# One block for the relation projection with the query split on ScalarE and GpSimd, and one-hot tiles kept in HBM by the first graph convolution

## The chip, the core and the metric

The kernel runs on one core of a Trainium2 chip. A core has five engines that run their own instruction streams and meet at semaphores: TensorE (PE in the profile; its weight loads are PEld), VectorE (DVE), ScalarE (ACT), GpSimd (POOL) and SyncE (SP), which here only issues DMAs. Data lie in HBM, in SBUF (128 partitions) and in PSUM. The metric is the device time of one execution in microseconds (us); lower is better.

## The reference, cut to what matters

The program is a graph network on 3125 nodes of 256 features and 50000 edges sorted by destination: two attention convolutions, a mixture of four experts whose gates come from a second graph, a relation attention, and eight dense experts. Each of the four parts is added to x. What the change touches is the two convolutions, which share one edge list, and the relation attention, which uses the same list again:

```python
def _gat_conv(x, src, dst, W, a_src, a_dst, b, heads, out_c):      # twice: 8 heads of 32, 1 head of 256
    h = (x @ W).reshape(n, heads, out_c)
    s = jnp.einsum('nhc,hc->nh', h, a_src)
    d = jnp.einsum('nhc,hc->nh', h, a_dst)
    e = jax.nn.leaky_relu(s[src] + d[dst], NEG_SLOPE)
    ...                                                             # softmax over the edges of a node, sum of h[src]
def _L1_gnn_ref(node_features, ...):                                # relation attention, H = 4, D = 64
    enh = node_features + 0.1 * query_emb[None, :]
    Q = (enh @ Wq + bq).reshape(N, H, D)
    K = (enh @ Wk + bk).reshape(N, H, D)
    V = (enh @ Wv + bv).reshape(N, H, D)
    mod_k = K[src] + 0.2 * rel_w[edge_relations][:, None, :]
    scores = jnp.einsum('ehd,ehd->eh', Q[dst], mod_k) / D ** 0.5
    ...                                                             # softmax over the edges of a node, sum of V[src]
```

## The kernel before, in words

Nodes lie in 25 tiles of 128 (the last holds 53). Edges lie in 416 chunks of 128, and four chunks make a quad, so a pass over the edges has 104 quads. The node rows that an edge needs by its source are gathered from a table in HBM by GpSimd, one indirect DMA per chunk. The node values that it needs by its destination are spread on TensorE: a one-hot matrix (lane by edge) times the three bf16 parts of the values (the parts add up to the f32 value, PARTS = 3). This one-hot matrix, `onehotT`, is made per quad: a DMA copies the quad's row of lanes (`lane_rows` in HBM) to all partitions (`lanes`), and one VectorE comparison with the partition's number gives 128x512 bf16 values.

**The convolutions** (`fused_attention`, called c1_a and c2_a, which the trace shows both as c_a) go over 13 blocks of 8 quads. GpSimd gathers all quads in order (L2505), up to 16 quads ahead. SyncE loads `lanes` four quads ahead (L2517), VectorE compares (`mark`, L2372), TensorE spreads (`expand`, L2594). When a block is gathered and spread, VectorE does its softmax, and the weighing and summing of the block runs beside the next one. In the second convolution the sorting of another graph's edges runs between the steps (`aside`).

**The relation attention** starts with three blocks in a row, and at a block's end every engine waits for all others. The first loads three small tensors (`load_weights`, L1765), the second scales them on VectorE (L2874 to L2876), the third is `turn_and_project`: VectorE takes the row statistics (L1555 on) and normalizes (L1644), TensorE turns the tiles (L1693), ScalarE copies them with the shift added (L1740), TensorE multiplies by wq and wkv (L1705), VectorE adds the biases (L1665), and SyncE writes each group of four tiles of `kv` to the gather table (L1626). A fourth block then splits the whole `query` (128x6400) into its three bf16 parts on VectorE (`split_parts`, L1175 and L1177): round, subtract, round, subtract, round.

**The scores** (`gather_scores`, r_a) go over the 104 quads with rings of four. Per quad GpSimd gathers four times 128 rows of 2 KB (L1102); it waits for the quad four before to be used, listed and spilled. SyncE writes half of the gathered rows to `spill` (L1111). ScalarE's queue loads `lanes` (L1148) and `kinds` (the relation of each edge, L1151), and issues the loads of quad q + 4 when VectorE has marked quad q. VectorE marks quad q + 2 within step q (L1031 for kinds, L1033 for the one-hot matrix), then adds, multiplies and reduces (L1052, L1059, L1067); TensorE spreads query and relation (L1131, L1135).

Of the kernel before, what the change touches and what calls it, by code (L numbers as in the profile page):

```python
# [13 lines left out]
P = 128  # L14
# [796 lines left out]
def open_graph(nc, ctx, g, typed):  # L811
# [4 lines left out]
    g.type_rows = nc.dram_tensor(f"{g.name}_type_rows", (g.chunks, P), BF16).ap() if typed else None  # L816
    g.slot_of = sb("slot_of", [1, g.chunks], I32)
# [153 lines left out]
def gather_scores(nc, c, g, name, table, spill, node_parts, NV, heads, width, store, relation=None,  # L971
# [18 lines left out]
    with ExitStack() as s:  # L990
# [8 lines left out]
        lanes = sb("lanes", [P, RING, K, P], BF16)  # L999
        onehotT = sb("onehotT", [P, 2, K, P], BF16)  # L1000
# [17 lines left out]
        with nc.Block() as block:  # L1018
            @block.vector
            def _(v):  # L1020
# [100 lines left out]
            def _(pe):  # L1121
                registers = TileRegisters(nc, mybir.EngineType.PE, g)

                def expand(q, h):
# [3 lines left out]
                    for k in range(K):  # L1128
                        n, i = k // per_bank, k % per_bank
                        for part in range(PARTS):  # L1130
                            last = nc.tensor.matmul(psE[:, h, n, i * NV:(i + 1) * NV], onehotT[:, h, k, :],  # L1131
# [7 lines left out]
                def body(q, b):  # L1139
                    expand(q, b % 2)  # L1140
# [4 lines left out]
            def _(act):  # L1145
                def name_edges(q, b):

                    act.dma_start(lanes[:, b, :, :], g.lane_rows[bass.ds(q * K, K), :].unsqueeze(0)  # L1148
                                  .broadcast_to([P, K, P])).then_inc(named[b], 16)
# [7 lines left out]
                def body(q, b):  # L1157
# [4 lines left out]
                    if not (isinstance(q, int) and q + RING >= quads):  # L1162
                        act.wait_ge(ready, q + 1)
# [1111 lines left out]
def fused_attention(nc, c, g, name, table, node_parts, heads, width, agg, tables, beside=None, aside=None):  # L2275
# [24 lines left out]
    with ExitStack() as s:  # L2300
# [10 lines left out]
        lanes = sb("lanes", [P, MARKS, K, P], BF16)  # L2311
# [51 lines left out]
        with nc.Block() as block:  # L2363
            @block.vector
            def _(v):
# [3 lines left out]
                def mark(q):  # L2369
                    v.wait_ge(named[q % MARKS], 16 * (q // MARKS + 1))  # L2370
# [140 lines left out]
            def _(sp):  # L2511
                aside_steps = Beside(aside.sync(sp)) if aside is not None else None
                for q in range(quads):
                    if aside is not None:
                        aside.resume_due(aside_steps, q - MARKS)
                    wait_after(sp, marked, q + 1 - MARKS)
# [3 lines left out]
                    for spot in (*range(BQ - 1, BQ + GAPS),) if i == 0 else (i - 1,):  # L2520
                        for p in pieces(k - (i == 0), spot):
                            beside.sync(sp, p)
                if aside is not None:
# [140 lines left out]
def graph_attention(nc, c, g, name, x, norm, W, att_src, att_dst, bias, heads, scratch, out, h_rows, again=None,  # L2664
                    kept_xT=None, more_loads=(), beside=None, normed=None, aside=None, load_beside=None):
# [8 lines left out]
    with ExitStack() as s:  # L2674
# [48 lines left out]
        fused_attention(nc, c, g, f"{name}_a", table, node_parts, H, HC, agg, tables, beside=beside, aside=aside)  # L2723
# [109 lines left out]

def relation_attention(nc, c, g, w, xs, scratch):
# [3 lines left out]
    with ExitStack() as s:  # L2838
# [16 lines left out]
        prep = sem("prep")  # L2855
        split = sem("split")
        with ExitStack() as q:
            query = q.enter_context(nc.sbuf_tensor("r_query", [P, NT, D], F32))
            with ExitStack() as t:
                xT = t.enter_context(nc.sbuf_tensor("r_xT", [P, KD, NP], F32))  # L2860
                wq = t.enter_context(nc.sbuf_tensor("r_wq", [P, KD, D], F32))
                bq = t.enter_context(nc.sbuf_tensor("r_bq", [P, D], F32))
                wkv = t.enter_context(nc.sbuf_tensor("r_wkv", [P, KD, 2 * D], F32))
                bkv = t.enter_context(nc.sbuf_tensor("r_bkv", [P, 2 * D], F32))
                kv = t.enter_context(nc.sbuf_tensor("r_kv", [P, NT, 2 * D], F32))
                load_weights(nc, "r_w", [
# [496 lines left out]
```

## Time and profile before

| | |
|---|---|
| median of 3 runs | 3796.68 us (3790.2 to 3797.73) |
| the profiled execution | 3803.26 us, of which the span of the profile is 3801.1 us |
| busy share of the span | PE 66%, DVE 63%, POOL 48%, PEld 42%, ACT 29% |
| granted TensorE clock, mean | 0.781 |

The span is the time from the first to the last recorded instruction. No engine is busy all through: the program is a row of stages that follow one another, each with its own slowest engine, so a time saved counts only where that engine works or waits.

### The profile page before, as it was taken

To read this page: it belongs to the slowest core of one execution; us is meant where nothing else is said; L and a number is where in the kernel's file an instruction comes from. 1 tells how busy PE (TensorE), PEld (TensorE's weight loads), DVE (VectorE), ACT (ScalarE), POOL (GpSimd) and SP (SyncE) were. 2 spreads that over 40 slices of the span, in tenths; PEclk is the share of its full clock that TensorE was granted. 3 is DMA by queue.
4 is the path that set the end of the run, shared out by engine and by line. 5 is a ranking of instruction groups with operands and counts; after the bars stand their busy time and mean duration, and the time that the engine had idled before them with its cause. 6 is when DMAs were issued, how large, how long until landed. Compare 5 with 4: busy or idle time off the path is not lost. (4 is left out here: it accounts for less than half of the span.)

```text
span 3801.1 us, 48491 instructions
## 1 busy us (share of the span) xinstructions
PE 2515.3 (66%) x11025; PEld 1601.4 (42%) x11026; DVE 2379.4 (63%) x6409; ACT 1117.8 (29%) x2852; POOL 1827.5 (48%) x1895
## 2 busy tenths in 40 slices
PE   0456655434656651799867748887818853999998
PEld 0333433223434431466645423333316642656556
DVE  5467877757767657244436588887869988233333
ACT  0233443223544541355532100000014430332333
POOL 1277777347777743677700047777718952000000
PEclk9777887766877885899968855555559986799999
DMA  2555455225445533222501269999927741200000
GB/s 81 118 128 133 128 132 132 35 67 133 131 121 126 135 70 97 34 35 31 59 23 46 85 205 347 347 349 329 328 90 214 217 128 47 32 1 0 0 0 34
DMA packets 360103, 451.31 MB, mean 119 GB/s; under 512 B 97168, under 2 KB 299942, under 8 KB 359806
## 3 DMA queue, kind: packets, MB, share of 16 engines
q0 software_dynamic: 82944, 223.79, 22.4%
q1 hardware_dynamic: 250552, 201.93, 18.1%
q10 hardware_dynamic: 26438, 23.66, 2.0%
q8 instruction: 66, 1.08, 0.1%
q14 instruction: 103, 0.84, 0.1%
HBM read 370.35 MB, written 78.88 MB: 118 GB/s over the span
## 5 line engine op out<-in xcount | busy, mean ns | idle before, releaser
L2505 POOL DMA_INDIRECT c_a_rows<-table,g_src_col x832 | 809.9, 973 | 353.2 <-issue 238.5
L1102 POOL DMA_INDIRECT r_a_rows<-table,r_a_slot x416 | 395.7, 951 | 463.9 <-DVE r_a_slot L1023 327.9
L2612 PE MATMUL c_a_psA<-c_a_rows,c_a_onehot 128*128 128x273 f32 (+1 forms) x1664 | 525.2, 454 | 86.1 <-ACT c_a_rows L2547 59.3
L1131 PE MATMUL r_a_psE<-r_query_parts,r_a_onehotT 128*128 x1248 | 342.0, 413 | 149.5 <-DVE r_store L1067 103.0
L2394 DVE TENSOR_TENSOR c_agg<-c_agg,c_a_psA 128x273 f32 (+1 forms) x832 | 356.0, 428 | 104.4 <-PE c_a_psA L2612 69.7
L2612 PEld LDWEIGHTS c_a_psA<-c_a_rows,c_a_onehot 128*128 128x128 f32 x1664 | 326.3, 216 | 207.3 <-ACT c_a_rows L2547 108.5
L2537 ACT ACTIVATE c_a_onehot<-iota,g_lane_col 128x128 f32<-128x128 f32 x832 | 265.7, 390 | 307.9 <-PE c_a_psA L2612 283.0
L2505 POOL DMA_INDIRECT t_a_rows<-table,g_src_col x288 | 272.5, 946 | 143.9 <-issue 83.9
L3183 DVE SCALAR_TENSOR_TENSOR xs<-l_e_psY,l_gate,xs 128x256 f32 (+1 forms) x200 | 83.5, 478 | 345.7 <-PE l_e_psY L3123 345.4
L1414 POOL TENSOR_TENSOR r_c_rows<-r_c_rows,r_store 128x256 f32<-128x256 f32 x312 | 233.5, 778 | 106.2 <-DMA r_c_rows<-spill 104.5
L3144 ACT ACTIVATE l_e_hidden<-l_e_psH,l_bias,l_scale 128x512 f32<-128x512 f32 (+1 forms) x224 | 162.7, 731 | 359.4 <-PE l_e_psH L3111 359.0
L1480 PE MATMUL r_c_psA<-r_c_rows,r_c_onehot 128*128 128x261 f32 x832 | 212.1, 398 | 64.7 <-DVE r_c_onehot L1491 28.0
L1131 PEld LDWEIGHTS r_a_psE<-r_query_parts,r_a_onehotT 128*128 128x128 bf16 x1248 | 121.5, 120 | 218.5 <-issue 165.7
L1480 PEld LDWEIGHTS r_c_psA<-r_c_rows,r_c_onehot 128*128 128x128 f32 x832 | 151.2, 191 | 125.5 <-DVE r_agg L1504 76.7
L3111 PE MATMUL l_e_psH<-l_xT,l_w 128*128 (+2 forms) x448 | 182.6, 553 | 7.6 <-PEq L3257 7.4
L3111 PE MATMUL l_e_psH<-l_e_hidden,l_w 128*128 128x512 f32 (+1 forms) x448 | 181.1, 547 | 0.0
L1356 ACT ACTIVATE r_b_val<-r_b_ps 104x512 f32<-104x512 f32 x4 | 2.4, 597 | 607.2 <-PE r_b_ps L1316 607.2
L3123 PE MATMUL l_e_psY<-l_wo,l_e_hidden 128*128 128x256 f32 x800 | 180.7, 380 | 0.0
L2594 PE MATMUL c_a_psE<-c_node_parts,c_a_onehotT 128*128 x832 | 96.0, 187 | 120.8 <-DVE c_a_onehotT L2372 118.9
L2384 DVE TENSOR_TENSOR c_a_rows<-c_a_rows 128x256 f32<-128x256 f32 x416 | 170.5, 420 | 3.4 <-ACT c_a_rows L2570 3.4
L1504 DVE TENSOR_TENSOR r_agg<-r_agg,r_c_psA 128x261 f32 x416 | 158.7, 421 | 14.7 <-PE r_c_psA L1480 11.8
L3123 PEld LDWEIGHTS l_e_psY<-l_wo,l_e_hidden 128*128 128x128 f32 x800 | 151.8, 190 | 37.9 <-issue 10.3
(608 smaller groups left out, 4492.6 us busy)
## 6 DMA issues: line engine op xcount, KB each, us to landing
spill<-r_a_rows SPq DMA_DIRECT2D x104, 512.0 KB
r_c_rows<-spill SPq DMA_DIRECT2D x104, 512.0 KB, 4.9
c_a_lanes<-g_lane_rows SPq DMA_DIRECT2D x208, 128.0 KB, 3.3
c_a_rows<-table,g_src_col POOLq DMA_INDIRECT x832
r_a_lanes<-g_lane_rows ACTq DMA_DIRECT2D x104, 128.0 KB
t_a_lanes<-g_lane_rows SPq DMA_DIRECT2D x72, 128.0 KB
r_a_kinds<-g_type_rows ACTq DMA_DIRECT2D x104, 64.0 KB
r_a_rows<-table,r_a_slot POOLq DMA_INDIRECT x416
```

The lines of the kernel that those rows point to most:

```text
L1102: nc.gpsimd.indirect_dma_start(out=rows[:, b, k, :], out_offset=None, in_=table[:, :], in_offset=bass.IndirectOffsetOnAxis(ap=slot[:, b, k ...
L1131: last = nc.tensor.matmul(psE[:, h, n, i * NV:(i + 1) * NV], onehotT[:, h, k, :], nodes_flat[:, bass.ds(tiles[k] * (PARTS * NV) + part * N ...
L1414: last = nc.gpsimd.tensor_tensor(per_head, per_head, store_flat[:, bass.ds((q * K + k) * W, heads)].unsqueeze(2) .broadcast_to([P, heads, ...
L1480: nc.tensor.matmul(ps[:, (K * b + k) % BANKS, 0:AW], onehot[:, b, k, :], weighted, start=True, stop=True).then_inc(summed, 1)
L2384: nc.vector.tensor_tensor(per_head, per_head, mine[:, width:width + H].unsqueeze(2) .broadcast_to([P, H, width // H]), ALU.mult).then_inc( ...
L2394: nc.vector.tensor_tensor(place, place, psA[:, n % BANKS, 0:RW], ALU.add).then_inc(added, 1)
L2505: nc.gpsimd.indirect_dma_start(out=rows[:, q % RQ, k, 0:width + H], out_offset=None, in_=table[:, :], in_offset=bass.IndirectOffsetOnAxis( ...
L2537: nc.scalar.activation(onehot[:, q % RING, k, :], c.iota[:, :], ACT.Abs, bias=g.lane[:, chunk:chunk + 1], scale=-1.0).then_inc(measured, 1)
L2612: nc.tensor.matmul(psA[:, n % BANKS, 0:RW], onehot[:, q % RING, k, :], rows[:, q % RQ, k, :], start=True, stop=True).then_inc(summed, 1)
L3111: last = nc.tensor.matmul(psA[:, banks[layer] + m, 0:tiles * P], weights[:, e, k, m * P:(m + 1) * P], src, start=(k == 0), stop=(k == inpu ...
L3123: last = nc.tensor.matmul(psB[:, e % 2, t // 2, (t % 2) * D:(t % 2 + 1) * D], bufs[-1][:, e % 2, k, t * P:(t + 1) * P], last_w[:, e, k, :] ...
L3144: nc.scalar.activation(bufs[layer][:, e % 2, m, 0:tiles * P], psA[:, banks[layer] + m, 0:tiles * P], func, bias=bias[:, e, m:m + 1], scale ...
```

## The change: what it does

It has two parts.

**Relation projection.** `load_weights`, the scaling block, `turn_and_project` and the splitting block become one block, `project_relation`. SyncE loads all small tensors and weights there; VectorE starts with the row statistics, scales `shift` after them, and does the scaling and splitting of `relation` (64x64) at the end. `query` and `kv` are no longer kept whole, but in two buffers of a group each. As soon as VectorE has taken a group's query, ScalarE rounds it to a part (L2990 of after) and GpSimd subtracts that part (L3005 of after), in turns: three roundings and two subtractions per group, for seven groups.

**One-hot tiles.** In the first convolution (`marks="store"`) SyncE also writes each quad's `onehotT` to a new HBM tensor, `marks`, and VectorE's `mark` waits for the write of four quads before. The second convolution (`marks="load"`) and the scores load `onehotT` from there in place of `lanes`, so their comparisons (L2372 there, L1033) are gone. In the second convolution SyncE's load waits for TensorE's spread of four quads before. In the scores ScalarE's loads for quad q + 4 now wait until TensorE has spread quad q (`spread`) instead of until VectorE has marked it (`ready`).

The core of the diff:

```diff
@@ gather_scores
-        lanes = sb("lanes", [P, RING, K, P], BF16)
-        onehotT = sb("onehotT", [P, 2, K, P], BF16)
+        onehotT = sb("onehotT", [P, RING, K, P], BF16)
...
-                    if R:
-                        nc.vector.tensor_scalar(kindT[:, h, :, :], kinds[:, b, :, :], c.number[0:R, :], None,
-                                                ALU.is_equal)
-                    nc.vector.tensor_scalar(onehotT[:, h, :, :], lanes[:, b, :, :], c.number[:, :], None,
+                    nc.vector.tensor_scalar(kindT[:, h, :, :], kinds[:, b, :, :], c.number[0:R, :], None,
                                             ALU.is_equal).then_inc(ready, 1)
...
-                    act.dma_start(lanes[:, b, :, :], g.lane_rows[bass.ds(q * K, K), :].unsqueeze(0)
-                                  .broadcast_to([P, K, P])).then_inc(named[b], 16)
+                    act.dma_start(onehotT[:, b, :, :].rearrange("p k l -> p (k l)"),
+                                  g.marks[bass.ds(q, 1), :, :].rearrange("a p l -> (a p) l")).then_inc(named[b], 16)
...
-                        act.wait_ge(ready, q + 1)
+                        act.wait_ge(spread, q + 1)
                         name_edges(q + RING, b)
@@ fused_attention
                 def mark(q):
+                    if marks == "load":
+                        return
+                    if marks == "store":
+                        wait_after(v, kept_marks[q % MARKS], 16 * (q // MARKS))
                     v.wait_ge(named[q % MARKS], 16 * (q // MARKS + 1))
...
+                def store_marks(q):
+                    sp.wait_ge(marked, q + 1)
+                    sp.dma_start(g.marks[q, :, :], onehotT[:, q % MARKS, :, :].rearrange("p k l -> p (k l)")
+                                 ).then_inc(kept_marks[q % MARKS], 16)
...
+                    if marks == "load":
+                        wait_after(sp, spread, q + 1 - MARKS)
+                        sp.dma_start(onehotT[:, q % MARKS, :, :].rearrange("p k l -> p (k l)"), g.marks[q, :, :]
+                                     ).then_inc(named[q % MARKS], 16)
+                        continue
+                    if marks == "store" and q >= MARKS:
+                        store_marks(q - MARKS)
                     wait_after(sp, marked, q + 1 - MARKS)
...
-                    pe.wait_ge(marked, q + 1)
+                    if marks == "load":
+                        pe.wait_ge(named[q % MARKS], 16 * (q // MARKS + 1))
+                    else:
+                        pe.wait_ge(marked, q + 1)
@@ project_relation (new; TensorE's turn and project are as in turn_and_project)
+            def take(i):
+                t0, n = groups[i]
+                for k in range(n):
+                    v.wait_ge(made, 2 * (t0 + k) + 1)
+                    if k == 0:
+                        wait_after(v, rounded, PARTS * (i - 1))
+                    nc.vector.tensor_tensor(query[:, i % 2, k, :], psP[:, 2 * (t0 + k) % 4, 0:D], bq[:, :],
+                                            ALU.add).then_inc(taken, 1)
...
+            def round_parts(i):
+                t0, n = groups[i]
+                act.wait_ge(taken, 2 * (t0 + n) - 1)
+                for part in range(PARTS):
+                    wait_after(act, reduced, 0 if part == 0 else (PARTS - 1) * i + part)
+                    nc.scalar.activation(query_parts[:, t0:t0 + n, part, :], query[:, i % 2, 0:n, :],
+                                         ACT.Copy).then_inc(rounded, 1)
+
+            copy(0)
+            copy(1)
+            for i in range(len(groups)):
+                if i + 2 < len(groups):
+                    copy(i + 2)
+                round_parts(i)
...
+            for i, (t0, n) in enumerate(groups):
+                for part in range(PARTS - 1):
+                    pool.wait_ge(rounded, PARTS * i + part + 1)
+                    nc.gpsimd.tensor_tensor(query[:, i % 2, 0:n, :], query[:, i % 2, 0:n, :],
+                                            query_parts[:, t0:t0 + n, part, :], ALU.subtract).then_inc(reduced, 1)
@@ relation_attention
-                load_weights(nc, "r_w", [
...
-                turn_and_project(nc, c, "r_n", xs, xT, True, normed=normed, shift=shift, loads=[
...
-                    split_parts(step, query[:, :, :], [query_parts[:, :, k, :] for k in range(PARTS)], query[:, :, :])
...
+                project_relation(nc, c, t, g, w, xs, normed, relation, relation_parts, resets, shift, query_parts, table)
@@ two_convolutions
-                    w["L0_gnn_att_src1"], w["L0_gnn_att_dst1"], w["L0_gnn_b1"], 8, scratch, relu, xs, load_beside=load_beside)
+                    w["L0_gnn_att_src1"], w["L0_gnn_att_dst1"], w["L0_gnn_b1"], 8, scratch, relu, xs, load_beside=load_beside, marks="store")
...
-                    aside=aside)
+                    aside=aside, marks="load")
```

How the instructions stand in a row, at the places that matter. An UNCONDITIONAL_BRANCH in these rows is where a block ends or begins. First VectorE at the start of the relation attention, just behind the last sum of the experts; before:

```order
L3183 SCALAR_TENSOR_TENSOR xs<-f_e_psY,f_gate,xs 128x256
L3094 UNCONDITIONAL_BRANCH
L2871 UNCONDITIONAL_BRANCH
L2874 TENSOR_SCALAR r_shift<-r_shift 128x2
L2875 TENSOR_SCALAR r_relation<-r_relation 64x64
L2876 TENSOR_SCALAR r_is_last<-r_resets 104x512
L2870 UNCONDITIONAL_BRANCH
L1635 UNCONDITIONAL_BRANCH
L1555 BN_STATS r_n_stats<-xs 128x6 x25
```

and of the change:

```order
L3328 SCALAR_TENSOR_TENSOR xs<-f_e_psY,f_gate,xs 128x256
L3239 UNCONDITIONAL_BRANCH
L2901 UNCONDITIONAL_BRANCH
L1553 BN_STATS r_n_stats<-xs 128x6 x25
L1556 BN_AGGR r_n_moments<-r_n_stats 128x2 x25
```

The three scalings have gone from between the experts and the statistics. Next VectorE from the last projected tile to the first list of the scores (`r_a_slot`, which starts the gathers); before:

```order
L1665 TENSOR_TENSOR r_kv<-r_n_psP,r_bkv 128x512
L1612 UNCONDITIONAL_BRANCH
L2884 UNCONDITIONAL_BRANCH
L1175 CAST r_query_parts<-r_query 128x25x256
L1177 TENSOR_TENSOR r_query<-r_query,r_query_parts 128x6400
L1175 CAST r_query_parts<-r_query 128x25x256
L1177 TENSOR_TENSOR r_query<-r_query,r_query_parts 128x6400
L1175 CAST r_query_parts<-r_query 128x25x256
...
L2883 UNCONDITIONAL_BRANCH
L1019 UNCONDITIONAL_BRANCH
L1023 COPY r_a_slot<-g1_src_col 128x4 x4
```

and of the change:

```order
L2922 TENSOR_TENSOR r_kv<-r_n_psP,r_bkv 128x512
L2935 TENSOR_SCALAR r_relation<-r_relation 64x64
L2936 TENSOR_SCALAR r_is_last<-r_resets 104x512
L1173 CAST r_relation_parts<-r_relation 64x64
L1175 TENSOR_TENSOR r_relation<-r_relation,r_relation_parts 64x64
...
L2885 UNCONDITIONAL_BRANCH
L1019 UNCONDITIONAL_BRANCH
L1023 COPY r_a_slot<-g1_src_col 128x4 x4
```

The five instructions over the whole query have left VectorE, and a block's end with them. Last ScalarE in the relation projection, up to the first load of the scores; before:

```order
L1549 ACTIVATE r_n_rstd<-r_n_moments 128x25
L1740 ACTIVATE r_xT<-r_n_psX,r_shift 128x512 x12
L1740 ACTIVATE r_xT<-r_n_psX,r_shift 128x128 x2
L1612 UNCONDITIONAL_BRANCH
L1144 UNCONDITIONAL_BRANCH
L1148 DMA r_a_lanes<-g1_lane_rows 128x512
```

and of the change:

```order
L2982 ACTIVATE r_xT<-r_n_psX,r_shift 128x512 x6
L2990 ACTIVATE r_query_parts<-r_query 128x4x256 x3
L2982 ACTIVATE r_xT<-r_n_psX,r_shift 128x512 x2
L2990 ACTIVATE r_query_parts<-r_query 128x4x256 x3
...
L2982 ACTIVATE r_xT<-r_n_psX,r_shift 128x128 x2
L2990 ACTIVATE r_query_parts<-r_query 128x4x256 x6
L2990 ACTIVATE r_query_parts<-r_query 128x256 x3
L2885 UNCONDITIONAL_BRANCH
L1142 UNCONDITIONAL_BRANCH
L1146 DMA r_a_onehotT<-g1_marks 128x512
```

Between the copies of two groups now stand three roundings, and each of the last two waits for a subtraction on GpSimd; behind the last copy stand nine.

## Rows read from the trace of the kernel before

**Rows 1.** The chain that ended last, shares of the span by engine, from the page:

```profile
PE 14%; DVE 0%; ACT 0%; issue 0%; DVEq 0%; ACTq 0%
```

**Rows 2.** Busy time by stretch: first and second convolution, projection, scores:

```profile
core 0: us, PE busy (x) PEld busy (x) DVE busy (x) ACT busy (x) POOL busy (x), PEclk, DMA share, GB/s
158.70:693.10 534.40, 304.10 (x1292) 199.39 (x1292) 394.02 (x1102) 203.94 (x536) 407.67 (x416) 0.77 0.52 131
843.60:1382.80 539.20, 308.70 (x1311) 201.81 (x1311) 377.71 (x1266) 277.00 (x727) 409.91 (x424) 0.78 0.52 129
...
2107.90:2180.90 73.00, 72.19 (x250) 45.12 (x250) 34.34 (x71) 8.44 (x14) 0.00 (x0) 0.97 0.21 81
...
2220.50:2763.00 542.50, 433.38 (x2496) 197.08 (x2496) 438.60 (x924) 0.00 (x0) 395.71 (x416) 0.50 1.00 336
```

**Rows 3.** Timeline, start of the relation attention: start us, length us, engine, line:

```profile
2087.38 0.37 SPq L1765 DMA_DIRECT2D r_shift<-in_L_gnn_query_emb  x1
...
2094.58 8.27 DVE L1555 BATCH_NORM_STATS2 r_n_stats<-xs 128x6 f32<-128x256 f32 x25 [0.53 <-PEq L2870]
...
2106.43 3.97 DVE L1644 TENSOR_SCALAR r_normed<-xs,r_n_moments,r_n_rstd 128x256 f32<-128x256 f32 x12
```

**Rows 4.** Timeline, ScalarE in the projection, two groups in a row and the last copies:

```profile
2122.67 1.26 ACT L1740 ACTIVATE r_xT<-r_n_psX,r_shift 128x512 f32<-128x512 f32 x2 [10.39 <-PE r_n_psX L1693]
...
2133.86 1.26 ACT L1740 ACTIVATE r_xT<-r_n_psX,r_shift 128x512 f32<-128x512 f32 x2 [9.93 <-PE r_n_psX L1693]
...
2167.12 0.62 ACT L1740 ACTIVATE r_xT<-r_n_psX,r_shift 128x128 f32<-128x128 f32 x2 [9.60 <-PE r_n_psX L1693]
```

**Rows 5.** Timeline, end of the projection, the splitting and the first list of the scores:

```profile
2175.84 0.42 DVE L1665 TENSOR_TENSOR r_query<-r_n_psP,r_bq 128x256 f32<-128x256 f32 x1 [0.17 <-PE r_n_psP L1705]
...
2180.13 0.69 DVE L1665 TENSOR_TENSOR r_kv<-r_n_psP,r_bkv 128x512 f32<-128x512 f32 x1 [1.29 <-PE r_n_psP L1705]
2183.64 6.82 DVE L1175 CAST r_query_parts<-r_query 128x6400 bf16<-128x6400 f32 x1 [2.82 <-PEq L1612]
...
2218.86 0.18 DVE L1175 CAST r_relation_parts<-r_relation 64x64 bf16<-64x64 f32 x1
...
2219.60 0.38 DVE L1023 COPY r_a_slot<-g_src_col 128x4 int32<-128x4 int32 x4 [0.55 <-PEq L2883]
```

**Rows 6.** Groups by shape, ScalarE, 256 and 2048 elements: busy, mean ns | idle before:

```profile
L1745 ACT ACTIVATE xs<-c_h_psP 128x256 f32<-128x256 f32 x50 | 19.2, 383 | 29.3 <-PE c_h_psP L1705 29.3
...
L1360 ACT ACTIVATE r_b_val<-r_b_val 104x2048 f32<-104x2048 f32 x1 | 1.9, 1909 | 36.6 <-DVE r_b_val L1298 36.6
```

**Rows 7.** Groups by shape, GpSimd's elementwise work:

```profile
L1414 POOL TENSOR_TENSOR r_c_rows<-r_c_rows,r_store 128x256 f32<-128x256 f32 x312 | 233.5, 778 | 106.2 <-DMA r_c_rows<-spill 104.5
...
L2741 POOL TENSOR_TENSOR c_agg<-c_agg,c_share 128x1280 f32<-128x1280 f32 x2 | 15.1, 7574 | 0.0
...
L2745 POOL TENSOR_TENSOR xs<-xs,c_bias_row 128x1280 f32<-128x1280 f32 x2 | 5.9, 2942 | 0.2
```

**Rows 8.** Groups by shape, GpSimd's gathers: busy, mean ns | idle before, by releaser:

```profile
L2505 POOL DMA_INDIRECT c_a_rows<-table,g_src_col x832 | 809.9, 973 | 353.2 <-issue 238.5 <-POOLq L2714 100.0 <-PE c_a_psA L2612 14.6
L1102 POOL DMA_INDIRECT r_a_rows<-table,r_a_slot x416 | 395.7, 951 | 463.9 <-DVE r_a_slot L1023 327.9 <-issue 114.0 <-DMA spill<-r_a_rows 17.0
L2505 POOL DMA_INDIRECT t_a_rows<-table,g_src_col x288 | 272.5, 946 | 143.9 <-issue 83.9 <-POOLq L2714 56.4 <-PE t_a_psA L2612 3.7
```

**Rows 9.** The scores' one-hot comparison: ns min/median/max, first and last start:

```profile
L1033 DVE TENSOR_SCALAR r_a_onehotT<-r_a_lanes,number x104: 328/339/572, 2224.0 to 2754.7; 128x512 bf16<-128x512 bf16 x104
```

**Rows 10.** Issuing the scores' kinds loads on ScalarE's queue: ns min/median/max:

```profile
L1151 ACTq DMA_DIRECT2D r_a_kinds<-g_type_rows x104: 472/1004/1404, 2220.0 to 2731.9; - x104
```

**Rows 11.** A load of 512 KB in the stage behind, from issue to landing (us):

```profile
r_c_rows<-spill SPq DMA_DIRECT2D x104, 512.0 KB, 4.9
```

**Rows 12.** Waits, first convolution, 150 to 720 us: total us, times, longest us:

```profile
DVE c_a_z L2408 <- DMA c_a_rows<-table,g_src_col: 90.1, 13, 25.2
```

More of the change, by code:

```diff
@@ L816, in open_graph @@
     g.type_rows = nc.dram_tensor(f"{g.name}_type_rows", (g.chunks, P), BF16).ap() if typed else None
+    g.marks = nc.dram_tensor(f"{g.name}_marks", (g.chunks // QUAD, P, QUAD * P), BF16).ap() if typed else None
     g.slot_of = sb("slot_of", [1, g.chunks], I32)
@@ L1122, in _, with expand @@
                 registers = TileRegisters(nc, mybir.EngineType.PE, g)
-                def expand(q, h):
+                def expand(q, b):
+                    h = b % 2
                     tiles = registers.of(q, h)
@@ L1130, in expand @@
                         for part in range(PARTS):
-                            last = nc.tensor.matmul(psE[:, h, n, i * NV:(i + 1) * NV], onehotT[:, h, k, :],
+                            last = nc.tensor.matmul(psE[:, h, n, i * NV:(i + 1) * NV], onehotT[:, b, k, :],
                                                     nodes_flat[:, bass.ds(tiles[k] * (PARTS * NV) + part * NV, NV)],
@@ L1139, in body @@
                 def body(q, b):
-                    expand(q, b % 2)
+                    expand(q, b)
                 ring_loop(pe, quads, body)
@@ L2272, in loads, with fused_attention @@
         return made
-def fused_attention(nc, c, g, name, table, node_parts, heads, width, agg, tables, beside=None, aside=None):
+def fused_attention(nc, c, g, name, table, node_parts, heads, width, agg, tables, beside=None, aside=None, marks=None):
     H, K, BC, NB = heads, QUAD, g.block, g.blocks
@@ L2310, in fused_attention @@
         rows = sb("rows", [P, RQ, K, RW])
-        lanes = sb("lanes", [P, MARKS, K, P], BF16)
+        lanes = sb("lanes", [P, MARKS, K, P], BF16) if marks != "load" else None
+        kept_marks = [sem(f"kept_marks{b}") for b in range(MARKS)]
         onehotT = sb("onehotT", [P, MARKS, K, P], BF16)
@@ L2522, in _ @@
                             beside.sync(sp, p)
+                if marks == "store":
+                    for q in range(quads - MARKS, quads):
+                        store_marks(q)
+                    for b in range(MARKS):
+                        sp.wait_ge(kept_marks[b], 16 * (quads // MARKS))
                 if aside is not None:
@@ L2664, in graph_attention @@
 def graph_attention(nc, c, g, name, x, norm, W, att_src, att_dst, bias, heads, scratch, out, h_rows, again=None,
-                    kept_xT=None, more_loads=(), beside=None, normed=None, aside=None, load_beside=None):
+                    kept_xT=None, more_loads=(), beside=None, normed=None, aside=None, load_beside=None, marks=None):
     HC = W.shape[1]
@@ L2722, in graph_attention @@
         agg = sb("agg", [P, g.slots, AW])
-        fused_attention(nc, c, g, f"{name}_a", table, node_parts, H, HC, agg, tables, beside=beside, aside=aside)
+        fused_attention(nc, c, g, f"{name}_a", table, node_parts, H, HC, agg, tables, beside=beside, aside=aside, marks=marks)
         share = sb("share", [P, g.slots, H])
@@ L2854, in relation_attention @@
         g.is_last = sb("is_last", [g.cp, 4, P])
[L2855 to L2856 removed]
         with ExitStack() as q:
[L2858 removed]
+            query_parts = q.enter_context(nc.sbuf_tensor("r_query_parts", [P, NT, PARTS, D], BF16))
             with ExitStack() as t:
[L2860 to L2865, printed above, removed]
[L2866 to L2888 removed]
```

129 lines of the change are left out of this document (109 added, 20 removed).

## The prediction

> **What bounds the kernel now.** I read the page first. Its chain that ended last [rows 1] covers 14% of the span, the dense experts at the end, which the change leaves alone, so the answer has to come from the stages themselves. The table by stretch [rows 2] gives those that the change touches. In both convolutions GpSimd issues gathers nearly all the time. The groups of gathers [rows 8] show why: a gather takes 0.95 to 0.97 us, the gap named "issue" behind it adds some 0.3 us, and all real waits together are small (14.6 us for TensorE over 832 gathers). In the scores the same holds: 395.7 us busy and 114.0 us of issue gaps make 509.7 us of the 542.5 us; 17.0 us are waits for spilled rows, and 463.9 - 327.9 - 114.0 - 17.0 = 5.0 us are other waits (the 327.9 us lie ahead of the stage). The DMA share there is 1.00. VectorE, with 438.6 us, and TensorE, with 433.4 us, are busy, but neither paces the stage. In the projection TensorE is busy 72.2 of 73.0 us at a granted clock of 0.97, and GpSimd does nothing. Around the projection the timeline [rows 3, 5] shows two stretches with nothing beside them: 7.2 us from the first small load (2087.38) to the statistics (2094.58), and 38.8 us from the end of the last bias (2180.82) to the first list of the scores (2219.60), of which five passes over the query take 6.82 us each.
>
> **The head of the projection.** The statistics are now the first work of the one block, so they can start where the first load was issued, 7.2 us earlier. Behind them stands one small scaling of `shift`, priced at 0.2 us by the 64x64 operation that takes 0.18 us [rows 5]. The nine loads have the 11.85 us of the statistics as cover (2094.58 to 2106.43); before, three of them were issued and landed within the 7.2 us. Without that cover their issue and landing would stand on the path, some 7 us, and the gain would be gone. Gain: 7.0 us.
>
> **The end of the projection.** The splitting goes to ScalarE and GpSimd. TensorE's work per group does not change, and the copies of two groups in a row start 11.19 us apart [rows 4]. In that period ScalarE has to do the two copies (1.26 us) and a chain of three roundings and two subtractions. A rounding of 1024 elements is not in the trace; from 383 ns for 256 and 1909 ns for 2048 [rows 6] it is 1.04 us (an estimate on the line between them). A subtraction of 1024 elements on GpSimd is not there either: by the bias row, 2942 ns for 1280, it is 2.35 us; by the other row of 1280, 7574 ns, 6.06 us [rows 7]. A handover between engines I take as 0.17 us, the idle time before a bias operation that waits for TensorE [rows 5], five times. The chain is then 3 x 1.04 + 2 x 2.35 + 5 x 0.17 = 8.7 us, and with the copies 9.9 us, less than 11.19 us: ScalarE keeps up, its copies come in time, and the loop stays TensorE's.
>
> I take 2.35 us because the third row, 778 ns for 256 in the mean of 312, gives 3.0 ns an element with the fixed cost of each instruction in it, nearer to 2.3 than to 5.9, and because VectorE is busy for only 34.3 of the 73.0 us [rows 2], in small operations. The Trainium skill, "SBUF — State Buffer", section "Who interferes with whom", says that a VectorE instruction with two SBUF inputs makes a GpSimd instruction that reads SBUF wait, and one with a single SBUF input outside the two-port modes does not. The bias operations read PSUM and one SBUF row, so by that rule the low price holds; no run here shows these two side by side.
>
> Now the end itself, on the clock of the profile of before. The last copies end at 2167.74, so the chain of the fifth full group runs from there to 2176.4. The query of the sixth is taken at 2176.26 [rows 5], so its chain runs to 2185.1. The last group has one tile: 3 x 0.38 + 2 x 0.78 + 0.85 = 3.6 us, to 2188.7. VectorE's small work on `relation` and the last write of `kv` lie beside it (before, that write and the block's end took 2.82 us behind 2180.82). From the block's end to the first list it was 0.56 us (2219.04 to 2219.60), so the list starts at 2189.2 instead of 2219.60. Gain: 30.4 us. What is late next is this ScalarE and GpSimd chain, 7.9 us behind TensorE.
>
> **The scores.** 104 comparisons of 0.339 us [rows 9] leave VectorE, 35 us. GpSimd paces the stage, and it waits for VectorE hardly at all, so these 35 us are not a gain. What can come of them lies between 0 and the 22.0 us of waits of GpSimd. I take 2 us: the mean gather here is 951 ns, against 946 ns in the stage of the small graph [rows 8], and 416 x 5 ns is 2.1 us, the price of what disturbs GpSimd. The load of `marks` has the bytes of the load that it replaces (128 KB a quad), so the full DMA share speaks neither way.
>
> **The convolutions.** The second loses 104 comparisons of about that length, 9% of VectorE's 377.7 us. Its gathers are at most 416 x 27 ns = 11.2 us longer than 946 ns each; 9% of that is 1 us, which I take, between 0 and 11.2. The first gains 104 writes of 128 KB on SyncE's queue, and `mark` waits for the write of four quads before. I cost it at nothing: DMA share 0.52, and VectorE waits 90.1 us for gathers, 6.9 us in each of 13 blocks [rows 12], which covers one late write of the 4.9 us that a load of four times the size takes [rows 11]. Without that cover it would be 13 x 4.9 = 64 us.
>
> **Sum.** 7.0 + 30.4 + 2 + 1 = 40.4 us. Against the profiled execution's 3803.26 us that is 3762.9 us. That execution is 6.6 us above the median of the runs, 3796.68 us, so the forecast is 3796.7 - 40.4 = 3756 us, 1.1% faster. A difference of 0.2%, 7.6 us, is about what a measurement can tell from none.
>
> **Rivals.** *GpSimd's pace takes the gain back (the slower side).* With 6.06 us a subtraction, a chain is 16.1 us and ScalarE's row of chains and copies paces the projection: from 2123.93 six chains, the remaining copies (4.4 us) and a last chain of 5.0 us end at 2229.9, the list starts 10.8 us later than before, and with the head's 7.0 us the net is 4 us slower: 3798 us with the other terms. It decides from 5.75 us a subtraction, 5.6 ns an element, and one row of 1280 has 5.9 [rows 7]. Against it: the other rows. A milder form, 3.0 ns, gives about 4 us less: 3760 us.
>
> *Late one-hot loads in the scores.* The lead falls from four quads to two, 10.4 us at 542.5/104 = 5.2 us a quad. Issuing takes 1.0 us for kinds [rows 10] and some 0.3 us for the other, and a load of 4.9 us [rows 11] leaves 4 us. VectorE's step of 3.9 us (438.6/104 less the comparison) also has 1.3 us of slack per quad. It costs only from a flight of about 10.4 us on; at 10.7 us it would be 104 x 0.3 = 31 us: 3787 us. For it speaks the DMA share of 1.00.
>
> *The comparisons held GpSimd back.* If each removed comparison had blocked GpSimd for its length, 208 x 0.339 = 70 us would come back and the time be 3689 us; but the whole excess of gathers over 946 ns is 2.1 us in the scores and 11.2 us in the second convolution, so at most 3746 us. The Trainium skill, "SBUF — State Buffer", section "SBUF: two separate sides", has this as a rule: a VectorE operation in a two-port mode keeps GpSimd from writing its descriptors. The gathers' durations bear it out here only to that small extent.
>
> *The writes delay the first convolution*, by a few us per block beyond its cover: up to 3770 us.
>
> *The one-hot part does nothing*, since GpSimd paces all three stages: 3759 us, which I count with the forecast.
>
> **How the numbers follow.** Forecast (3748 to 3766 us) 0.72; GpSimd's pace 0.10, of it 0.04 at the full price; late loads 0.07; comparisons 0.06; writes 0.05. The range 3743 to 3774 us leaves out the full price, most of the late loads, and part of the writes, and its low end is the cap of the comparisons less the noise of 3 us between runs. Faster by over 0.2%: 0.94; within: 0.03; slower: 0.03.
>
> **What would show it.** The statistics start with the first load; three roundings and two subtractions per group with copies still 11.2 us apart; a subtraction of 2.3 to 3.1 us; the list about 8 us behind the last `kv`; the scores still some 540 us, GpSimd's gathers 1.2 us apart; the first convolution as long as before. The forecast is wrong if subtractions take over 4 us, if VectorE waits for kinds or one-hot loads, or if the scores become shorter by more than 10 us.

## The result

The changed kernel takes 3752.56 us, the median of 5 runs (3750.09 to 3755.09), against 3797.09 us (3790.2 to 3797.73) of the kernel before on the same chip: ratio 0.9881, 95% interval 0.9868 to 0.9894, 1.2% faster. Forecast were 3756 us and a range of 3743 to 3774 us. The profiled execution took 3750.18 us, 53.1 us less than the one of before, of which about 9 us are chance: that one lay 6.2 us above the median of its runs, this one 2.4 us below.

The table by stretch, first and second convolution, projection, scores, to be read against [rows 2]:

```profile
core 0: us, PE busy (x) PEld busy (x) DVE busy (x) ACT busy (x) POOL busy (x), PEclk, DMA share, GB/s
158.90:694.60 535.70, 305.16 (x1292) 200.45 (x1292) 394.21 (x1102) 203.94 (x536) 408.98 (x416) 0.77 0.61 156
847.20:1384.60 537.40, 298.56 (x1311) 194.45 (x1311) 350.74 (x1162) 277.29 (x727) 408.21 (x424) 0.78 0.51 129
2105.30:2178.60 73.30, 72.47 (x250) 45.21 (x250) 34.43 (x72) 25.85 (x31) 23.61 (x12) 0.97 0.21 81
2185.70:2713.50 527.80, 432.95 (x2496) 196.69 (x2496) 411.70 (x819) 0.00 (x0) 394.09 (x416) 0.50 1.01 345
```

The convolutions and the projection are as long as before within 2 us; in the projection ScalarE and GpSimd now work 24 to 26 us beside a TensorE that loses nothing. The gains lie around the projection, and, more than I had put there, in the scores. The timeline of its head and of its end, against [rows 3, 5]:

```profile
2087.98 0.48 DVE L3328 SCALAR_TENSOR_TENSOR xs<-f_e_psY,f_gate,xs 128x256 f32<-128x256 f32 x1 [0.72 <-PE f_e_psY L3268]
2091.92 0.37 SPq L2889 DMA_DIRECT2D r_shift<-in_L_gnn_query_emb  x1
2091.97 8.26 DVE L1553 BATCH_NORM_STATS2 r_n_stats<-xs 128x6 f32<-128x256 f32 x25 [3.51 <-PEq L3462]
...
2173.99 1.06 ACT L2990 ACTIVATE r_query_parts<-r_query 128x1024 bf16<-128x1024 f32 x1 [1.01 <-DVE r_query L2917]
2175.13 2.13 POOL L3005 TENSOR_TENSOR r_query<-r_query,r_query_parts 128x1024 f32<-128x1024 f32 x1 [3.23 <-ACT r_query_parts L2990]
...
2177.29 1.06 ACT L2990 ACTIVATE r_query_parts<-r_query 128x1024 bf16<-128x1024 f32 x1 [2.24 <-POOL r_query L3005]
2177.83 0.69 DVE L2922 TENSOR_TENSOR r_kv<-r_n_psP,r_bkv 128x512 f32<-128x512 f32 x1 [1.29 <-PE r_n_psP L2960]
2178.42 2.17 POOL L3005 TENSOR_TENSOR r_query<-r_query,r_query_parts 128x1024 f32<-128x1024 f32 x1 [1.17 <-ACT r_query_parts L2990]
...
2183.96 0.42 ACT L2990 ACTIVATE r_query_parts<-r_query 128x256 bf16<-128x256 f32 x1 [0.78 <-POOL r_query L3005]
...
2184.68 0.38 DVE L1023 COPY r_a_slot<-g_src_col 128x4 int32<-128x4 int32 x4 [2.76 <-PEq L2885]
...
2185.65 0.95 POOL L1099 DMA_INDIRECT r_a_rows<-table,r_a_slot  x1 [1.72 <-DVE r_a_slot L1023]
```

The statistics start with the first load. Behind the last `kv` bias (to 2178.52) the chain ends at 2184.38, 5.9 us later, and the list is made at 2184.68. The gathers, grouped by shape, against [rows 8], and what GpSimd waited for in the scores:

```profile
L2508 POOL DMA_INDIRECT c_a_rows<-table,g_src_col x832 | 809.5, 973 | 353.4 <-issue 236.8 <-POOLq L2737 100.2 <-PE c_a_psA L2635 16.5
L1099 POOL DMA_INDIRECT r_a_rows<-table,r_a_slot x416 | 394.1, 947 | 128.4 <-issue 101.1 <-DMA spill<-r_a_rows 13.1 <-DVE r_store L1064 9.8
...
L3005 POOL TENSOR_TENSOR r_query<-r_query,r_query_parts 128x1024 f32<-128x1024 f32 x12 | 25.6, 2134 | 258.1 <-ACT r_query_parts L2990 258.1
```

From the first gather to the last the scores took 2185.7 to 2705.6 us, 519.9 us, where before they took 2220.6 to 2755.0, 534.4 us. How that can be, the timeline of GpSimd shows. Before, one place out of some 40:

```profile
2319.61 0.94 POOL L1102 DMA_INDIRECT r_a_rows<-table,r_a_slot  x1 [0.30 <-issue]
2320.86 0.94 POOL L1102 DMA_INDIRECT r_a_rows<-table,r_a_slot  x1 [0.30 <-issue]
2323.50 0.94 POOL L1102 DMA_INDIRECT r_a_rows<-table,r_a_slot  x1 [1.70 <-DMA spill<-r_a_rows]
```

and the changed kernel, as it goes nearly everywhere:

```profile
2306.05 0.94 POOL L1099 DMA_INDIRECT r_a_rows<-table,r_a_slot  x1 [0.30 <-issue]
2307.30 0.95 POOL L1099 DMA_INDIRECT r_a_rows<-table,r_a_slot  x1 [0.30 <-DMA spill<-r_a_rows]
2308.55 0.94 POOL L1099 DMA_INDIRECT r_a_rows<-table,r_a_slot  x1 [0.30 <-issue]
```

Undisturbed, gathers start 1.25 us apart, and a gap of 0.30 us is no wait, whatever releaser stands beside it. So the floor is 415 x 1.25 = 518.75 us, and I call what lies above it the **excess**: 15.7 us before, 1.2 us now.

### The profile page after: what moved, and what is told of

It reads as the page before. It is cut to its first block and busy times, and to the rows that moved or that the text cites. A ratio compares the mean times of both kernels' runs of the same rounds, so it can differ in the third digit from the quotient of the medians.

```text
span 3748.3 us, 48394 instructions
## 1 busy us (share of the span) xinstructions
PE 2506.3 (67%) x11025; PEld 1592.6 (42%) x11026; DVE 2290.9 (61%) x6196; ACT 1137.8 (30%) x2873; POOL 1851.3 (49%) x1909
## 5 line engine op out<-in xcount | busy, mean ns | idle before, releaser
L3268 PEld LDWEIGHTS l_e_psY<-l_wo,l_e_hidden 128*128 128x128 f32 x800 | 151.4, 190 | 38.3 <-issue 10.3
L916 PE MATMUL t_a_beside_psY<-f_w,t_a_beside_hidden 128*128 128x256 f32 x640 | 152.7, 389 | 9.1 <-ACT t_a_beside_hidden L925 9.1
```

What stands on the lines that cost most here:

```text
L3268: last = nc.tensor.matmul(psB[:, e % 2, t // 2, (t % 2) * D:(t % 2 + 1) * D], bufs[-1][:, e % 2, k, t * P:(t + 1) * P], last_w[:, e, k, :] ...
```

## The experiments

**Which part made the scores shorter.** Four kernels first. The scores alone as before (e1):

```diff
-act.dma_start(onehotT[:, b, :, :].rearrange("p k l -> p (k l)"), g.marks[...])
+act.dma_start(lanes[:, b, :, :], g.lane_rows[...].broadcast_to([P, K, P]))    # compared on VectorE
-act.wait_ge(spread, q + 1)
+act.wait_ge(ready, q + 1)
```

> The changed kernel with the scores alone as before (lanes loaded and compared on VectorE, loads released by `ready`). From first to last gather the scores took 534.4 us before and 519.9 us in the changed kernel. If something in the one-hot part made them shorter, they take about 534 us again and the time is 3752.6 + 14.5 = 3767 us, 0.792% below before. If those 14.5 us were only a difference between two executions, the stage stays at 520 to 527 us and the time at 3753 to 3758 us.

The same, but loaded from the kept tiles (e2):

```diff
-act.dma_start(lanes[:, b, :, :], g.lane_rows[...].broadcast_to([P, K, P]))
+act.dma_start(lanes[:, b, :, :].rearrange("p k l -> p (k l)"), g.marks[...])
-nc.vector.tensor_scalar(onehotT[:, h, :, :], lanes[:, b, :, :], c.number[:, :], None, ALU.is_equal)
+nc.vector.tensor_scalar(onehotT[:, h, :, :], lanes[:, b, :, :], 1.0, None, ALU.is_equal)
```

> The scores load the kept one-hot tile of each quad (128 KB in one piece from HBM) into `lanes`, and VectorE still makes onehotT from it with a comparison of the same size (equal to 1.0), released by `ready` as before. Only the source of the load differs from before. If the source (one row of 1 KB read by 128 partitions, against 128 rows) cost the transfers 14.5 us, the stage takes 520 us and the time is 3753 us. If VectorE's comparisons or the later release of the loads decide, it takes 534 us and the time is 3767 us.

The first of the two with the later release (e3):

```diff
-act.wait_ge(ready, q + 1)
+act.wait_ge(spread, q + 1)
```

> The scores as before (lanes and comparison), but the loads of quad q + 4 released when TensorE has spread quad q, as in the changed kernel. If the release decides (loads spread out differently between the gathers), the stage takes 520 us and the time is 3753 us; if the comparisons or the source decide, 534 us and 3767 us; if two quads of lead are too few for the loads, VectorE waits for them and the stage is longer than 534 us.

And the projection alone, the scores too as before (e4):

```diff
-                    scratch, relu, xs, load_beside=load_beside, marks="store")
+                    scratch, relu, xs, load_beside=load_beside)
-                    aside=aside, marks="load")
+                    aside=aside)
```

> The new projection block alone: no one-hot tile is kept or loaded, both convolutions and the scores as before. My terms for the head (7.0 us) and the tail (30.4 us) give 3797.1 - 37.4 = 3759.7 us; by the two traces (7.2 + 32.5 - 0.3 = 39.4 us) 3757.7 us. If the projection gains less than the traces say and the one-hot part the rest, 3765 us or more. The convolutions' cost of the one-hot part (writes in the first, none in the second) is this run's convolutions against those of the changed kernel: 0 to 2 us by the forecast, 4 us in the first by the traces.

Then the changed kernel again (e5), and with a comparison in the old one's place (e6):

> The changed kernel a second time. Its gathers in the scores were 1.25 us apart from the first to the last (415 x 1.25 = 518.8 us of the 519.9 us), 1.2 us in excess, where the variants that load lanes had 11 to 16 us in excess, in some 35 to 40 places, and the one that compares the kept tiles 6.3 us. If that is a property of the change, the excess is again under 3 us; if it is chance, it lies anywhere up to 12 us. Time 3752 us.

```diff
+nc.vector.tensor_scalar(compared[:, h, :, :], onehotT[:, b, :, :], 1.0, None, ALU.is_equal)
...                                   # `compared` is a tile that nothing reads
```

> The changed kernel with one more VectorE comparison of 128x512 bf16 per quad in the scores, of the loaded onehotT into a tile that nothing reads, in the place of the removed one. If VectorE's relief took away the gathers' excess (by 104 x 0.34 us less work ahead of the sums that free the buffers, or by holding GpSimd back less), the excess is again 6 us or more and the time about 3758 us. If the source of the load did it, the excess stays near 1 us and the time at 3753 us.

and at last the changed kernel with one more load per quad, from either source (e11, e12):

```diff
+act.wait_ge(more[b], ...)    # the load of four quads before
+act.dma_start(extra[:, b, :, :]..., g.marks[...])                                  # or
+act.dma_start(extra[:, b, :, :], g.lane_rows[...].broadcast_to([P, K, P]))
```

> The changed kernel with one more load of 128 KB per quad in the scores, again the quad's kept tile, into a buffer that nothing reads and that holds up neither VectorE nor TensorE. At 520 us the stage would have to move 378 GB/s. If GpSimd's 1.25 us a gather alone paces the stage, it stays at 520 to 522 us; if the transfers are at their limit (353 GB/s in the changed kernel's stage), 195.7 MB take 554 us.

> The same with one more load of the quad's row of lanes spread to all partitions (also 128 KB written, from 1 KB in HBM), with no comparison. If only the bytes count, the stage is as long as with one more kept tile, within 3 us. If the row that all partitions read is the slower source, as the 6 to 7 us between the two sources say, it is at least 6 us longer than that.

Measured (the scores from the start of the first gather to that of the last, in the profiled execution; the time with its ratio to before on the same chip):

| kernel | source, release, comparison | scores us | excess us | time us | ratio (interval) |
|---|---|---|---|---|---|
| before | lanes, early, yes | 534.4 | 15.7 | 3797.1 | |
| e4 | the same | 529.9 | 11.2 | 3754.7 | 0.9886 (0.9869 to 0.9903) |
| e1 | the same | 530.9 | 12.2 | 3759.4 | 0.9896 (0.9879 to 0.9913) |
| e3 | lanes, late, yes | 543.3 | 24.5 | 3769.4 | 0.9932 (0.9917 to 0.9946) |
| e2 | marks, early, yes | 525.1 | 6.3 | 3751.2 | 0.9873 (0.9854 to 0.9892) |
| e6 | marks, late, yes | 524.6 | 5.8 | 3751.6 | 0.9888 (0.987 to 0.9905) |
| changed | marks, late, no | 519.9 | 1.2 | 3752.6 | 0.9881 (0.9868 to 0.9894) |
| e5 | the same | 521.2 | 2.4 | 3749.1 | 0.9884 (0.9867 to 0.9902) |
| e11 | the same, one more marks | 523.7 | 5.0 | 3753.5 | one run |
| e12 | the same, one more lanes | 542.7 | 24.0 | 3762.3 | one run |

Five kernels with neither `lanes` nor one-hot comparison nor extra load in the scores (the changed one, e5, and e7 to e9 below) have between 1.2 and 3.3 us in excess, 2.0 in the mean; four with lanes released early (the fourth is e10, below) 10.1 to 15.7, mean 12.3; two with marks and a comparison 5.8 and 6.3, mean 6.0. These do not overlap, though each number is that of a single profile and a group spreads by up to 6 us. So the source of the load gives about 12.3 - 6.0 = 6.3 us, the missing comparison about 6.0 - 2.0 = 4 us, and the release nothing with marks (6.3 against 5.8) but 12 us to the worse with lanes. (The comparison with 1.0 in e2 and e6 takes 0.28 us, the one that it stands for 0.34 us.)

Where the two effects sit, the timelines of the scores show, the same way in all fourteen profiles. The comparison makes gathers longer. Where the one-hot comparison runs, 14 to 22 of the 416 gathers take over 1.00 us (up to 1.33 us), and 3 to 10 where it does not. Each of these 178 gathers, counted over all profiles, has a VectorE comparison running beside it (where the one-hot comparison is gone, it is that of the kinds, which stays), while of all gathers only 90 to 140 in a profile have one. One place in e6:

```profile
2336.11 0.34 DVE L1031 TENSOR_SCALAR r_a_kindT<-r_a_kinds,number 64x512 bf16<-64x512 bf16 x1
2336.17 1.30 POOL L1102 DMA_INDIRECT r_a_rows<-table,r_a_slot  x1 [0.30 <-issue]
...
2336.36 0.28 DVE L1033 TENSOR_SCALAR r_a_compared<-r_a_onehotT 128x512 bf16<-128x512 bf16 x1
```

The lanes make gaps longer: 9 to 31 gaps of over 0.40 us where `lanes` are loaded in the scores, 0 to 5 where they are not.

e11 and e12 show the source by itself: they move the same 390055 packets and 478.59 MB in the whole execution. GpSimd's waits (total us, times, longest us) in e11,

```profile
POOL r_a_rows L1101 <- issue: 112.3, 357, 2.0
POOL r_a_rows L1101 <- DMA spill<-r_a_rows: 15.3, 50, 0.3
```

and in e12:

```profile
POOL r_a_rows L1101 <- issue: 116.1, 346, 2.9
POOL r_a_rows L1101 <- DMA spill<-r_a_rows: 29.1, 55, 3.2
```

The same 128 KB cost 3 us as kept tiles and 22 us as a row that all partitions read. Of the gaps of over 0.40 us in e12, 8 end with a spilled row (12.3 us above the usual 0.30 us) and 15 are named "issue" (10.6 us), so for about half of the loss the profile names no releaser. In the first convolution's loads and the second's, at a DMA share of 0.61 and 0.51, the same direction is seen in the time to landing (last column), in the changed kernel:

```profile
c_a_lanes<-g_lane_rows SPq DMA_DIRECT2D x104, 128.0 KB, 3.8
...
g_marks<-c_a_onehotT SPq DMA_DIRECT2D x104, 128.0 KB, 3.7
c_a_onehotT<-g_marks SPq DMA_DIRECT2D x104, 128.0 KB, 2.5
```

Part of that difference are the writes beside the first: in the kernel before and in e4, which write no tiles, `lanes` land in 3.3 us. Why such a read is slower no run shows. My theory of bytes alone (554 us for e11, from 353 GB/s as the limit) fell too: the stage moved 371 GB/s in e11.

In e3 the landing of `lanes` is 5.0 and of a spill 8.9 us (6.4 in the changed kernel), and single gaps are long:

```profile
2484.58 0.95 POOL L1103 DMA_INDIRECT r_a_rows<-table,r_a_slot  x1 [0.30 <-issue]
2489.48 0.94 POOL L1103 DMA_INDIRECT r_a_rows<-table,r_a_slot  x1 [3.96 <-DMA spill<-r_a_rows]
```

The late release is that of my rival of the late loads, but the price is 12 us in place of 31, and the mechanism another: VectorE waits for the loads as in the kernel before (by the profiles twice, 5.6 us in both), and what has grown are the gaps before gathers. With the other source the late release costs nothing.

**GpSimd's pace.** Every subtraction twice (e7):

```diff
+nc.gpsimd.tensor_tensor(twice[:, 0:n, :], query[:, i % 2, 0:n, :], query_parts[:, t0:t0 + n, part, :], ALU.subtract)
 nc.gpsimd.tensor_tensor(query[:, i % 2, 0:n, :], query[:, i % 2, 0:n, :], ...
```

> The changed kernel with every subtraction on GpSimd made twice (the first into a tile that nothing reads): 4.3 us in place of 2.13 us for 1024 elements. By my step on ScalarE's row a chain is then 12.0 us and with the copies 13.3 us, over the 11.19 us of a group, so ScalarE's row paces: from 2121.5 us six chains (72.0), the copies between them (4.4) and a last chain of 4.2 end at 2202.1 in place of 2184.4 us: 17.7 us later, 3770 us. If GpSimd's work stays hidden behind TensorE and only the end grows, it is 2 x 2.13 + 2 x 0.67 = 5.6 us: 3758 us.

3767.4 us, ratio 0.9927 (0.991 to 0.9944), 18.3 us more than e5 on the same chip. From the statistics to the first gather it is 109.2 us (2093.7 to 2202.9), in the changed kernel 93.7: 15.5 us more. ScalarE's row in e7:

```profile
2149.01 1.05 ACT L2991 ACTIVATE r_query_parts<-r_query 128x1024 bf16<-128x1024 f32 x1
2154.39 1.06 ACT L2991 ACTIVATE r_query_parts<-r_query 128x1024 bf16<-128x1024 f32 x1 [4.33 <-POOL r_query L3008]
2159.82 1.06 ACT L2991 ACTIVATE r_query_parts<-r_query 128x1024 bf16<-128x1024 f32 x1 [4.37 <-POOL r_query L3008]
2160.78 1.25 ACT L2983 ACTIVATE r_xT<-r_n_psX,r_shift 128x512 f32<-128x512 f32 x2
2161.92 1.05 ACT L2991 ACTIVATE r_query_parts<-r_query 128x1024 bf16<-128x1024 f32 x1
```

The copy follows the third rounding with no idle time, and the next chain starts 12.9 us after the last: ScalarE's row paces, not TensorE. The step by which that rival was priced is shown.

**The cover of the head.** VectorE waits for the small tables first (e8):

```diff
+v.wait_ge(tables_loaded, 16 * 3)
 row_statistics(nc, v, step, x, stats, moments, rstd, asked, rooted)
```

> The changed kernel with VectorE waiting for the three small tables ahead of the row statistics, so that the statistics no longer cover the nine loads. The last load is issued at 2096.5 us, 4.5 us behind the start of the statistics, and a small load takes about 3 us to land: if the cover is what the head's gain rests on, the statistics start about 7.5 us later and the time is 3760 us; if the loads' landing lay on the path anyway further down, 3753 us.

3759.1 us, ratio 0.9912 (0.9895 to 0.9928), 9.9 us more than e5. Its statistics wait for the last load:

```profile
2096.74 8.27 DVE L1553 BATCH_NORM_STATS2 r_n_stats<-xs 128x6 f32<-128x256 f32 x25 [13.46 <-DMA r_resets<-g_reset_rows]
```

13.46 us idle in place of 3.51: the cover hides 9.95 us, and the time grows by as much, within its interval of 6 us.

**The tail on VectorE.** The chain behind the last `kv` made shorter (e9):

```diff
...
+reduce(len(groups) - 2, 0)          # VectorE subtracts for the sixth group
+take(len(groups) - 1)
+reduce(len(groups) - 2, 1)
...
+split_parts(step, last, ...)        # and splits the last group alone
...                                  # the small work on `relation` moves to the third group
```

> The changed kernel with the end of the projection rearranged: VectorE subtracts for the sixth group (1.09 us in place of 2.13 us, from 6.82 us for 6400 elements) and splits the last, one-tile group alone; the small work on `relation` moves to the third group. If the chain of roundings and subtractions is what ends last, as I said, the end of the last rounding comes from 2184.4 to about 2181.7 us, the gathers start 5 us behind the last `kv` in place of 7.7 to 7.9 us, and the time falls by 2.7 us to about 3749 us, which only the trace can tell. If the last write of `kv` to the table (issued 0.8 us behind its bias) ends the block, the gap stays at 7 us or more.

3745.87 us, ratio 0.9877 (0.9856 to 0.9898). The time cannot be told from the changed kernel's; the trace can:

```profile
2172.63 0.69 DVE L2922 TENSOR_TENSOR r_kv<-r_n_psP,r_bkv 128x512 f32<-128x512 f32 x1 [0.42 <-PE r_n_psP L2976]
2173.23 1.22 DVE L2935 TENSOR_TENSOR r_query<-r_query,r_query_parts 128x1024 f32<-128x1024 f32 x1
...
2175.93 0.29 DVE L1173 CAST r_query_parts<-r_query 128x256 bf16<-128x256 f32 x1
...
2177.74 0.95 POOL L1099 DMA_INDIRECT r_a_rows<-table,r_a_slot  x1 [11.05 <-DVE r_a_slot L1023]
```

The gathers start 5.1 us behind the last `kv` in place of 7.8 (2177.83 to 2185.65), as expected: the chain did end last.

**The writes in the first convolution**, with second convolution and scores as before (the scores' edit is that of e1; e10):

```diff
-                    aside=aside, marks="load")
+                    aside=aside)
```

> The new projection and the writes of the one-hot tiles in the first convolution, which nothing reads: second convolution and scores as before. The first convolution took 533.2 and 532.1 us from first to last gather without the writes, and 532.5 to 534.9 us with them in eight executions; the stretch from there to the second convolution 151.7 and 151.3 us without, 151.8 to 153.8 us with. If the writes cost the 1 to 2 us by which those means differ, the time is that of the projection alone plus 1 to 2 us, 3757 us; if as forecast they cost nothing, 3755 us. By the rival of delayed writes it would be 3764 us or more. The scores, with lanes again, should have 11 to 16 us in excess of 1.25 us a gather.

3757.4 us, ratio 0.9909 (0.9893 to 0.9925). First to last gather 532.1 us, from there to the second convolution 154.8 us, excess of the scores 10.1 us. Over all profiles the first convolution is 532.1 to 534.9 us with the writes and 532.1 and 533.2 us without, and the stretch behind it 151.8 to 154.8 us against 151.3 and 151.7 us. From the first gather of the first convolution to the first of the second it is 686.7 us in the mean of the twelve profiles with the writes (684.4 to 688.3), and 683.4 and 684.9 us in the two without: the writes cost some 2.5 us by the traces (two ranges that just overlap), most of it behind the convolution. That is far from a few us in each of 13 blocks, so the rival by which they delay each block is out. By the times they cost 5 us (35.0 us below before, where the projection alone is 40.5 below), within intervals of 6 us: more than the 2.5 us is not shown.

## Why the prediction was right, and where it was off

**Head.** Forecast 7.0 us. The gap from the experts' last sum to the statistics fell from 10.67 us (2083.91 to 2094.58) to 3.51: 7.2 us. Right; that the cover is what it rests on is shown by e8, at 9.95 us rather than "some 7 us".

**Projection.** From the statistics to the last `kv` bias 85.9 us, before 85.6: TensorE sets the pace, as forecast, and e7 shows what would have ended that.

**Tail.** Forecast 30.4 us. From the start of the last `kv` bias to the list it is 6.85 us (2177.83 to 2184.68), before 39.47 [rows 5]: 32.6 us. A subtraction takes 2.13 us (2.35 forecast), a rounding 1.06 (1.04), and handing over 0.04 to 0.08 us (0.17), so that a chain is 7.7 us and not 8.7. e9 shows that this chain ends last.

**Scores: the step that failed.** I wrote "I take 2 us", and that equal bytes of the load make the DMA share speak "neither way". The means of the profiles put it at 12.3 - 2.0 = 10.3 us (14.5 between the two first profiles), within the bounds of 0 and 22 that I had kept. I had priced only the mean length of a gather, and that price was about right: before, 19 gathers of over 1.00 us hold 2.0 us above the usual 0.95 us a gather. What I had at nothing were the gaps between gathers: 13 of them, over 0.40 us, hold 13.2 us of the 15.7 us above the usual 0.30 us a gap. The sums of waits [rows 8] hide this: "issue" and "spill" hold the usual 0.30 us gaps and the long ones together. And the load that I replaced byte for byte was what made them, as e11 and e12 show. My own mark for a wrong forecast, scores shorter by more than 10 us, is met by the two first profiles.

The rival by which comparisons held GpSimd back, 70 us at full length, is worth 4 us. The Trainium skill, "SBUF — State Buffer", section "SBUF: two separate sides", has a VectorE operation in a two-port mode keep GpSimd from writing descriptors for the whole instruction. The traces agree in part: every gather of over 1.00 us has a comparison beside it, but most comparisons beside a gather leave it at its usual 0.95 us. By e5 and e6 (2.4 and 5.8 us) the added comparison costs about a tenth of its 104 x 0.28 = 29 us, and the gathers of over 1.00 us hold 1.0 and 3.4 us above the usual length. In which mode the comparisons ran no run shows.

**Convolutions.** The second is 535.5 to 537.3 us with loaded tiles and 536.6 to 537.9 us without: 1 us, as forecast. The writes in the first, 0 by the forecast, cost some 2.5 us by the traces (e10).

**Sum.** The terms as traced come to 7.2 + 32.6 - 0.3 + 10.3 + 1 = 50.8 us, less 2.5 us for the writes: 48.3 us. Timed were 44.5 us, and 41.1 us by e5, each with 5 to 7 us to either side, where 40.4 were forecast. The projection alone was timed at 40.5 us, and by its terms it is 39.5. The gain in the scores is in the times too: e1 and e10, which write the tiles but load lanes in the scores, came 35.7 and 35.0 us below before, some 7 us less than the changed kernel. What the times do not settle is whether the one-hot part is worth 9 us in all, as the traces say, or the 1 to 4 us by which the changed kernel beats the projection alone: that difference is within the intervals, and one stage that nobody changed takes 7 us more in half of the profiles (last section). So that the total came out so near the forecast is partly luck: by the traces the scores gave 8 us and the tail 2 us more than I allowed, the writes took 2.5 us that I had at nothing, and the times happened to come out below the sum.

## What to carry to other kernels

When an engine issues at a fixed pace, subtract that pace from its stage before pricing its waits: the sum over many short gaps hides the few long ones, and these are what a change can remove. Two loads of equal bytes are not equal: in a stage whose DMA share is 1.00, ask also whether each partition reads a row of its own or all read the same one. Work that stands alone behind a stage goes for nothing beside a loop that another engine paces, as long as its chain stays below that pace (here 9.0 of 11.2 us; at 12.9 us it paced).

## Unexpected on the chip

From the last gather of the second convolution to the first of the small graph the fourteen profiles take either 152.4 to 154.8 us or 159.5 to 160.3 us, whatever the kernel. The table of 1512 to 1532 us shows it; first the changed kernel, then e5, which is the same kernel:

```profile
1512.00:1532.00 20.00, 12.80 (x111) 12.68 (x109) 0.89 (x3) 9.18 (x52) 0.00 (x0) 0.77 0.56 82
```

```profile
1512.00:1532.00 20.00, 20.00 (x97) 20.00 (x98) 0.00 (x0) 8.92 (x43) 0.00 (x0) 0.50 0.36 52
```

TensorE's granted clock is 0.77 in the one and 0.50, the lower of the two levels (1.2 GHz), in the other, and the projection of that stage takes 7 us longer. So it is in all fourteen: 0.50 in the seven longer ones, 0.64 to 0.81 in the others. Two profiles of one kernel can thus differ by 0.2% in a stage that nobody changed.
